# Two of the 36 samples of a token from image rows instead of gathered columns

## The edit

A second sample leaves the gathers: GpSimd fetches 34 per tile, and a buffer of the ring has 136 corners instead of 144 (the 36th sample's corners, cleared once, were multiplied and summed as well). The reduce of a tile is split in two, since the last group now has seven samples. Both samples of a chunk have their own rows, weights and places. The first sample's hats and sums are in the MLP: two stages ahead of the transposes of `x1`, three behind the second matmul, into bank 5 or 4. The second sample's are where those of the one sample were, in the attention, and VectorE adds its product to the first's. SyncE fetches both samples' rows at the beginning of the experts of the unit, ahead of that unit's front, instead of in the MLP.

```diff
-FETCHED = GP - 1
+DENSE = 2
+FETCHED = GP - DENSE
...
+STAGES = DENSE * (NB // 2)
+EARLY = 2
+DENSE_BANKS = (5, 4)
...
+        rows_b = sb("rows_b", [2 * PAD, 2, CH])
+        wts_b = sb("wts_b", [128, CH])
+        rows = (xflat[0:2 * PAD], rows_b[:, :, :])
+        place = (hT[0:2 * PAD, 1], rows_b[:, 0])
+        row_wts = (hT[:, 0], wts_b[:, :])
         hats2 = xflat[0:2 * PAD].rearrange("p a n -> p (a n)")
...
-        ring = sb("ring", [128, RING, GP * CORNERS, CG])
+        ring = sb("ring", [128, RING, FETCHED * CORNERS, CG])
...
-                            dense(now)
+                            dense((0, 1))
                         experts_front((i, j) if att else None, (p, fronts[h]) if live[h] else None, third,
-                                      2 * s + h, g if att else 0, now)
+                                      2 * s + h, g if att else 0, now if att else None, then, (p, fronts[h] + 1))
...
-                    sp.dma_start(row_d[i * NJ + j].rearrange("q (t p) -> p q t", p=TT), drow[:, :, :])\
+                    sp.dma_start(row_d[i * NJ + j].rearrange("k q (t p) -> p (k q) t", p=TT),
+                                 drow.rearrange("p k q t -> p (k q) t"))\
                         .then_inc(d_rows_out, 16)
...
             def load_rows(i, j, gd, fronts):
 
                 p, f = fronts_done(fronts)
-                sp.wait_ge(d_kept, FIRST + gd)
+                sp.wait_ge(d_kept, FIRST + DENSE * gd)
...
-                sp.dma_start(xflat[0:2 * PAD].rearrange("p a n -> p (a n)"),
-                             row_d[gd, 0:2].rearrange("a n -> (a n)").partition_broadcast(2 * PAD)).then_inc(d_rows_in, 16)
-                for dy in range(DY):
-                    sp.dma_start(row_wts[dy * CG:(dy + 1) * CG], row_d[gd, 2 + dy].partition_broadcast(CG))\
+                for k in range(DENSE):
+                    sp.dma_start(rows[k].rearrange("p a n -> p (a n)"),
+                                 row_d[gd, k, 0:2].rearrange("a n -> (a n)").partition_broadcast(2 * PAD))\
                         .then_inc(d_rows_in, 16)
+                    for dy in range(DY):
+                        sp.dma_start(row_wts[k][dy * CG:(dy + 1) * CG], row_d[gd, k, 2 + dy].partition_broadcast(CG))\
+                            .then_inc(d_rows_in, 16)
...
-                if then:
-                    i, j, gd = dense_chunk(*then)
-                    if j == 0:
-                        load_stripes(i)
-                    load_rows(i, j, gd, fronts)
...
-            def experts_front(unit, ahead, third, s, n_att, now):
+            def experts_front(unit, ahead, third, s, n_att, now, then, after):
+                if then:
+                    i, j, gd = dense_chunk(*then)
+                    if j == 0:
+                        load_stripes(i)
+                    load_rows(i, j, gd, after)
                 if ahead:
                     front(*ahead)
...
+                if then:
+                    gd = dense_chunk(*then)[2]
+                    for stage in range(EARLY):
+                        hats(gd, stage)
...
+                if then:
+                    for stage in range(EARLY, NB // 2):
+                        hats(gd, stage)
...
             def hats(gd, stage):
 
-                ks = (2 * stage, 2 * stage + 1)
-                for k in ks:
+                sample, pair = stage // (NB // 2), stage % (NB // 2)
+                if pair == 0:
+                    act.wait_ge(d_placed, FIRST + DENSE * gd + sample + 1)
+                for k in (2 * pair, 2 * pair + 1):
                     if stage:
-                        act.wait_ge(d_summed, FIRST + gd * NB + k - 1)
-                    else:
-                        act.wait_ge(d_placed, FIRST + gd + 1)
-                    act.activation(hat[k % 2], place, ACT.Abs, bias=dcol[0:2 * PAD, k:k + 1]).then_inc(d_distance, 1)
-                act.wait_ge(d_distance, FIRST + gd * NB + 2 * stage + 2)
+                        act.wait_ge(d_summed, FIRST + (DENSE * gd + sample) * NB + k - 1)
+                    act.activation(hat[k % 2], place[sample], ACT.Abs, bias=dcol[0:2 * PAD, k:k + 1]).then_inc(d_distance, 1)
+                act.wait_ge(d_distance, FIRST + DENSE * gd * NB + 2 * stage + 2)
                 act.activation(hats2, hats2, ACT.Relu, bias=dcol[0:2 * PAD, NB:NB + 1], scale=-1.0)\
                     .then_inc(d_hat_made, 1)
...
                     if now:
-                        hats(gd, q)
+                        hats(gd, NB // 2 + q)
...
                 if now:
-                    hats(gd, NT)
+                    hats(gd, NB // 2 + NT)
...
                 dve.tensor_tensor(
-                    corners, corners, wts_p.unsqueeze(2).broadcast_to([128, GP * CORNERS, CG]), ALU.mult)\
+                    corners, corners,
+                    wts_p[:, 0:FETCHED * CORNERS].unsqueeze(2).broadcast_to([128, FETCHED * CORNERS, CG]), ALU.mult)\
                     .then_inc(weighted, 1)
...
                 step.restart()
+                products = ring[:, bass.ds(t % RING, 1)].rearrange("p o e c -> p (o e) c")
+                whole = (G - 1) * P9 * CORNERS
+                step.did(dve.tensor_reduce(
+                    y[:, k % BLK % 2, 0:(G - 1) * CG].rearrange("p (g c) -> p g c", g=G - 1),
+                    products[:, 0:whole].rearrange("p (g e) c -> p g c e", g=G - 1), AX.X, ALU.add))
                 dve.tensor_reduce(
-                    y[:, k % BLK % 2].rearrange("p (g c) -> p g c", g=G),
-                    ring[:, bass.ds(t % RING, 1)].rearrange("p o (g e) c -> p (o g) c e", g=G), AX.X, ALU.add)\
+                    y[:, k % BLK % 2, (G - 1) * CG:], products[:, whole:].rearrange("p e c -> p c e"), AX.X, ALU.add)\
                     .then_inc(y_made, 1)
                 if follows(k):
                     keep_z(p * SLOTS2 + n, k - 1)
+                step.wait()
                 dve.wait_ge(y_made, FIRST + t + 1)
                 dve.sem_inc(ring_free, 1)
...
+                if then:
+                    set_places(dense_chunk(*then)[2])
...
                 normed_and_added(z, 1).then_inc(x2_made, 1)
+                if then:
+                    keep_part(*then, 0, half)
...
             def set_places(gd):
 
-                dve.wait_ge(d_rows_in, (gd + 1) * (16 * (1 + DY)))
-                step.did(dve.tensor_scalar(column_row, column_row, dcol[0:2 * PAD, NB + 1:NB + 2], 1.0, ALU.subtract, ALU.min))
-                step.wait()
-                dve.scalar_tensor_tensor(place, column_row, -1.0, stripe_row, ALU.max, ALU.add).then_inc(d_placed, 1)
-
-            def keep_part(p, f):
+                dve.wait_ge(d_rows_in, (gd + 1) * (16 * DENSE * (1 + DY)))
+                for k in range(DENSE):
+                    step.did(dve.tensor_scalar(rows[k][:, 0], rows[k][:, 0], dcol[0:2 * PAD, NB + 1:NB + 2], 1.0,
+                                               ALU.subtract, ALU.min))
+                step.wait()
+                for k in range(DENSE):
+                    dve.scalar_tensor_tensor(place[k], rows[k][:, 0], -1.0, rows[k][:, 1], ALU.max, ALU.add)\
+                        .then_inc(d_placed, 1)
+
+            def keep_part(p, f, sample, half):
 
                 gd = dense_chunk(p, f)[2]
-                dve.wait_ge(d_summed, FIRST + gd * NB + NB)
-
-                if not (isinstance(p, int) and p == 0 and f < 2):
-                    dve.wait_ge(z_made, FIRST + p * PAIR_TILES + (f - 2) // 2 * BLK + (BLK if f % 2 else PARTS[0][1]))
-                dve.tensor_tensor(part[:, f % 2], bank[0][:, 0:CH], row_wts, ALU.mult).then_inc(d_kept, 1)
+                dve.wait_ge(d_summed, FIRST + (DENSE * gd + sample + 1) * NB)
+                if sample == 0:
+
+                    if not (isinstance(p, int) and p == 0 and f < 2):
+                        dve.wait_ge(z_made, FIRST + p * PAIR_TILES + (f - 2) // 2 * BLK + (BLK if f % 2 else PARTS[0][1]))
+                    dve.tensor_tensor(part[:, f % 2], bank[DENSE_BANKS[half]][:, 0:CH], row_wts[0], ALU.mult).then_inc(d_kept, 1)
+                else:
+                    dve.wait_ge(d_kept, FIRST + DENSE * gd + sample)
+                    step.did(dve.tensor_tensor(row_wts[sample], bank[0][:, 0:CH], row_wts[sample], ALU.mult))
+                    step.wait()
+                    dve.tensor_tensor(part[:, f % 2], part[:, f % 2], row_wts[sample], ALU.add).then_inc(d_kept, 1)
...
-                if now:
-                    set_places(dense_chunk(*now)[2])
...
-                dve.wait_ge(table_out[1], STORES * per_parity(1))
-                step.did(dve.memset(ring[:, :, FETCHED * CORNERS:, :], 0.0))
-                step.restart()
...
                     if now:
-                        keep_part(*now)
+                        keep_part(*now, 1, 0)
...
-            def sum_columns(i, gd, stage):
-
+            def sum_columns(i, gd, stage, half):
+
+                sample, pair = stage // (NB // 2), stage % (NB // 2)
                 if stage == 0:
```

(87 more changed lines are left out.)

## What the kernel has to compute

```python
def dcn_core(x_proj, offset, mask_sm):                   # P = 9 samples, GROUP = 4, Cg = 32
    img = pad.reshape(N, Hin, Win, GROUP, Cg).transpose(0, 3, 1, 2, 4).reshape(N * GROUP, Hin * Win, Cg)
    ...
    samp = bilinear_sample(img, iy, ix, Hin, Win)         # 4 corners of each place, weighted
    samp = samp.reshape(N, GROUP, H, W, P, Cg)
    return jnp.einsum('nghwpc,nhwgp->nhwgc', samp, mask_sm).reshape(N, H, W, C)

def _L0_conv_ref(x, ...):
    xp = x @ w_in + b_in
    h = gelu(batch_norm(depthwise_conv3x3(x)))
    offset, mask = h @ w_off + b_off, softmax(h @ w_msk + b_msk)
    y = dcn_core(xp, offset, mask) @ w_out + b_out
    x = x + gamma1 * layer_norm(y, ln1_g, ln1_b)
    m = gelu(x @ w_fc1 + b_fc1) @ w_fc2 + b_fc2
    return x + gamma2 * layer_norm(m, ln2_g, ln2_b)

t = tokens(conv(x))
t = t + attention(layer_norm(t))                          # causal, within one image
t = t + experts(layer_norm(t))                            # two of eight, gated
```

## The kernel as it stood

| | |
|---|---|
| time, median of 3 runs | 8863.37 us (8855.81 to 8867.39) |
| profiled execution, own time | 8870.71 us |
| its span | 8868.9 us |
| busy: PE, PEld | 5270.0 us (59%), 3407.2 us (38%) |
| busy: DVE, ACT | 5564.4 us (63%), 2769.5 us (31%) |
| busy: POOL | 6556.7 us (74%) |
| chain that ended last | POOL 60%, issue 22%, PE 7%, DVE 4%, DMA 4% |
| mean granted TensorE clock | 0.78 |

### One profiled run, no edit

How to read it: one execution, slowest core, us unless ns; L and a number is a source line. 1 busy time by engine, 2 the same in 40 slices (tenths; PEclk the granted TensorE clock), 3 DMA queues, 4 the chain that set the end, 5 groups by cost and what they waited for, 6 DMA issues and landing times.

```text
span 8868.9 us, 85702 instructions
## 1 busy us (share of the span) xinstructions
PE 5270.0 (59%) x24752; PEld 3407.2 (38%) x24752; DVE 5564.4 (63%) x12091; ACT 2769.5 (31%) x6449; POOL 6556.7 (74%) x6898
## 2 busy tenths in 40 slices
PE   4456575555756476555665566654757556564566
PEld 2234353333533344333443344432434334342345
DVE  4666666666666666666576656765666666665555
ACT  2223232323323233222333233332323233232233
POOL 6777777777777777777777777777777777777771
PEclk7678787777877788777887778876878778776778
DMA  7333333232332323332232323332232323222220
GB/s 105 73 75 70 74 70 78 66 77 67 72 75 68 76 66 76 72 73 71 70 77 69 74 68 72 74 75 69 67 81 68 76 66 66 72 65 66 62 65 16
DMA packets 851881, 625.60 MB, mean 71 GB/s; under 512 B 551018, under 2 KB 734562, under 8 KB 851472
## 3 DMA queue, kind: packets, MB, share of 16 engines
q0 software_dynamic: 221200, 452.62, 20.1%
q1 hardware_dynamic: 629600, 167.72, 11.0%
q10 hardware_dynamic: 672, 0.24, 0.0%
HBM read 549.46 MB, written 70.57 MB: 70 GB/s over the span
## 4 chain that ended last, share of the span: by engine, by line
POOL 60%; issue 22%; PE 7%; DVE 4%; DMA 4%; SPq 1%; ACT 1%; POOLq 0%; DVEq 0%; another core or an unknown queue 0%; ACTq 0%
POOL ring L707 60%; DMA ring<-column_table,idx_r 3%; PE bank L1508 2%; PE bank L1544 2%; DVE y L1042 1%; PE bank L1517 1%; PE bank L1432 1%; SPq L523 1%; PE bank L1596 1%; DMA wts_r<-corner_weight 0%; PE bank L1684 0%; SPq L493 0%; DVE ring L1032 0%; PE bank L1661 0%; ACT arena L828 0%
## 5 line engine op out<-in xcount | busy, mean ns | idle before, releaser
L707 POOL DMA_INDIRECT ring<-column_table,idx_r x6860 | 6533.1, 952 | 2133.8 <-issue 2062.4
L1032 DVE TENSOR_TENSOR ring<-ring,bank 128x4608 f32<-128x4608 f32 x196 | 970.2, 4950 | 1025.5 <-POOLq L718 1024.3
L1042 DVE TENSOR_REDUCE y<-ring 128x128 f32<-128x4608 f32 x196 | 1570.9, 8015 | 16.8 <-remote 14.6
L1489 PE MATMUL bank<-ident,xn 112*128 112x112 f32 x224 | 54.9, 400 | 1720.5 <-DVE xn L968 1720.5
L1544 PEld LDWEIGHTS bank<-v,pT 112*112 112x112 f32 x6496 | 814.7, 180 | 256.6 <-issue 184.7
L1508 PE MATMUL bank<-kT,qT 128*112 128x448 f32 (+3 forms) x1792 | 819.4, 549 | 156.0 <-DVE arena L1144 149.0
L1544 PE MATMUL bank<-v,pT 112*112 112x128 f32 x6496 | 849.2, 277 | 51.4 <-DVE pT L1177 51.3
L1144 DVE TENSOR_SCALAR_CACHE_REDUCE arena<-bank 112x448 f32<-112x448 f32 x672 | 416.4, 624 | 523.0 <-PE bank L1508 493.8
L1517 PE MATMUL bank<-ident,arena 112*112 112x112 f32 x3248 | 497.2, 274 | 395.8 <-ACT arena L828 395.7
L1489 PEld LDWEIGHTS bank<-ident,xn 112*128 112x128 f32 x224 | 37.0, 217 | 1729.6 <-issue 1729.6
L1432 PE MATMUL bank<-xflat,stripes 116*128 116x448 f32 (+1 forms) x1120 | 598.7, 661 | 111.3 <-ACT xflat L790 111.3
(11 more groups left out here) (179 smaller groups left out, 7299.9 us busy)
## 6 DMA issues: line engine op xcount, KB each, us to landing
ring<-column_table,idx_r POOLq DMA_INDIRECT x6860
xflat<-dense_rows SPq DMA_DIRECT2D x56, 406.0 KB
column_table<-proj SPq DMA_DIRECT2D x196, 112.0 KB
corner_weight<-wts_s SPq DMA_DIRECT2D x56, 252.0 KB
wts_r<-corner_weight SPq DMA_DIRECT2D x196, 72.0 KB
hT<-dense_rows SPq DMA_DIRECT2D x224, 56.0 KB
tin<-tokens SPq DMA_DIRECT2D x56, 224.0 KB, 3.0
out<-xn SPq DMA_DIRECT2D x56, 224.0 KB
```

Source lines behind the costliest of these rows:

```text
L707: pool.indirect_dma_start(ring[:, r, e * CORNERS:(e + 1) * CORNERS, :].rearrange("p s c -> p (s c)"), None, source, bass.IndirectOffsetOnA ...
L1032: dve.tensor_tensor(corners, corners, wts_p.unsqueeze(2).broadcast_to([128, GP * CORNERS, CG]), ALU.mult)\
L1042: dve.tensor_reduce(y[:, k % BLK % 2].rearrange("p (g c) -> p g c", g=G), ring[:, bass.ds(t % RING, 1)].rearrange("p o (g e) c -> p (o g) ...
```

## On the chip

New time over old: 0.9842, so faster.

| | before | after |
|---|---|---|
| time, median of 8 runs each | 8863.3 us | 8721.8 us (8713.9 to 8730.8) |
| ratio, 95% interval | | 0.9842 [0.9831, 0.9853] |
| profiled execution, own time; span | 8870.7; 8868.9 us | 8711.1; 8709.3 us |
| busy: PE, DVE | 5270.0, 5564.4 us | 5889.2, 5570.4 us |
| busy: ACT, POOL | 2769.5, 6556.7 us | 3414.5, 6370.3 us |

The medians differ by 141.5 us.

What follows compares the result with a forecast made beforehand. The prediction took GpSimd's gathers to bound the kernel: 8,863 us less 246 us for 196 gathers, plus 35 us for stalls and a longer tail, gave about 8,650 us, between 8,605 and 8,770 us.

Steps and rivals of the forecast that it cites:

- 246 us off the path that sets the end: GpSimd's gathers: one in 35 goes, 196 in all at 1.257 us each, 246 us less.
- hide in VectorE's idle time in the MLP: MLP: five added stages, about 23 us unoverlapped, mostly hide beside VectorE's first norm and after the second matmul.
- allowance of 35 us: GpSimd's stalls and a longer tail: 35 us added back to the time after the 246 us saved.
- exposed sums in the units late in an image: Units late in an image have less idle time: perhaps 10 us each exposed, mostly absorbed by the ring of four tiles.
- 54 us less for the multiply: VectorE's multiply of a tile shrinks by 8 of 144 corners: 54 us less.
- 87 us for the reduce: VectorE's reduce of a tile shrinks by 8 of 144 corners: 87 us less.
- 599 us: TensorE: ten sums added per unit, 10.7 us each unit, from 598.7 us that ten sums now take for 56 units.
- The rival that was named: Every unit: 23 us exposed exceed 18.3 us idle, other engines bound, 263 us more, about 9,125 us; slower given 0.13.

## Review

### Why the prediction was right in its direction and 72 us too fast

**What the forecast had right.** It said that GpSimd's gathers bound the kernel and that 196 of 6,860 taken away are 246 us off the path that sets the end. The price came out so: with one gather per tile put back into the changed kernel, the time rose by 226 us, from 8721.8 to 8948.2 us. It said that most of the first sample's sums would hide in VectorE's idle time in the MLP. They do: VectorE now waits 233.5 us in all for those sums, 49.6 of them at the start, where it had waited 1,024 us for gathered tiles and still waits 418 us for them, and after the first 427 us GpSimd never waits longer than 0.3 us for the indices of a tile. With four fifths of those sums taken out of every MLP, the kernel got no faster (8744.7 us). How near the other engines now are to setting the pace was not tested: the chain that ended last stands 41% on GpSimd and 23% on TensorE, and stood 60% and 7% there before, so a third sample need not bring as much.

**The step that failed.** The forecast took 246 us for the gathers less an allowance of 35 us "for stalls of GpSimd and a longer tail", and looked for exposed sums in the units late in an image. The allowance is the term that was mis-sized: it came out as 87 us by the two profiled spans (105 us by the medians). The place was off too: the stalls are not late in an image but once, at the start. Before the first attention, the sums of chunks 0 and 1 stand with no other work beside them. The change doubles them, and in the profile after VectorE waits 26.3, 19.5, 23.3 and 25.6 us for four sums in a row where it had waited 23.8 and 26.9 us for two. With the smaller parts below, tiles 1 and 3 leave the ring later, and GpSimd, which has only four buffers, stands still for 26.4 and 41.3 us.

**The main cause of the measured outcome** is therefore: 196 gathers fewer on the engine that sets the pace, 246 us, of which 67.7 us are given back by these two stalls at the start. It was shown by cutting the bare sums at the start from five stages to one: the stalls fell from 67.7 to 9.5 us and the time to 8658.8 us, 63 us less. That this lies close to the 8,650 us forecast for the whole change is chance: the cut also takes away sums that the kernel before had at its start (VectorE's waits for them are 21.5 us with the cut, 94.8 us after the change and 50.7 us before it). So it shows that the bare start costs these 63 us, and not that the doubling of the sums alone does.

**The rest of the sum**, by the spans: -246.4 us for the gathers, +67.7 us of stalls, +7.3 us of waits for gathers to land (42.6 to 49.9 us), +1 us at the first gather, +10.3 us from the last gather to the end (178.5 to 188.8 us) make -160 us; the spans, 8868.9 and 8709.3 us, differ by 159.6 us. The +10.3 us are the gathers of the last eight tiles: from the last tile that VectorE waits for, it takes 526.7 us to the end before and 526.9 us after, since there GpSimd is ahead and the other engines set the pace.

**Smaller parts of the start.** The multiply of tile 3 came at 379.5 us instead of 292.1 us, 87.4 us later. Half of that, 44.1 us, are the longer waits for the sums; 16.1 us are longer waits for the fetched rows of chunks 0 and 1 (21.5 and 16.0 us instead of 11.5 and 9.9), now that both samples' rows are fetched; and 24.4 us stand ahead of tile 0. Of the second stall 22 us, from 405.1 to 427.1 us, are the fetch of the next indices, which stood behind a front's stores in SyncE's queue. The seven fronts ahead of the first tile run slower, since the store of a chunk's rows, one value at a time, has twice the values and VectorE waits for it before it writes the next chunk's: tile 0 is multiplied at 201.5 us instead of 177.1 us. With two buffers for the rows it was 181.7 us, the two stalls 54.0 instead of 67.7 us, and the kernel took 8708.7 us, 13 us less by the medians, which is hardly clear of the noise: the two profiled spans differ by 0.6 us. The Trainium skill, "DMA: Bandwidth & Descriptors", section "Rules for kernel authors", says that an access whose last dimension is not contiguous goes as one descriptor per element. The trace agrees: the packets under 512 B rose by 151,200, from 551,018 to 702,218, and 56 stores of 2,688 values more make 150,528.

**Terms beside the path.** The forecast's 54 us less for the multiply came out as 52.7 us (970.2 to 917.5); its 87 us for the reduce as 52 us (1570.9 to 1187.9 + 330.7), since the two halves take 7.75 us a tile, where the single reduce of before, 8.015 us for 4,608 values a partition, gives 7.57 us in proportion to the 4,352 that are left (an estimate). The sums on TensorE rose by 679 us, not 599 us, at 698 instead of 661 ns each. None of the three is seen to have moved the end, which the gathers set; no run varied the first two alone.

**The rival that was named**, that 23 us of sums would be exposed in each of 56 units and make the other engines the bound (9,125 us), had the right length for a chain (19.5 to 26.3 us where it stands bare) and the wrong place: it is exposed in full only for chunks 0 and 1, ahead of the first attention, where nothing stands beside it.

### What to carry to other kernels

When work is moved into the idle time of engines that wait for a slower one, look for the stretches where that idle time does not exist yet: a prologue that runs the same work with nothing beside it pays the whole chain, and a short ring hands the delay to the engine that sets the pace. An engine that sets the pace cannot make up for a stall: here 58 us of stall less at the start were 57.5 us less at the end (spans 8709.3 and 8651.8 us). And count the saving up to the last wait for that engine only: here the last 527 us kept their length.

### What the runs showed of the hardware

Most of the bare sums at the start ran at TensorE's lower clock. TensorE's timeline in the changed kernel (start us, us, instruction, idle before), one line for the two matmuls of a stage, four records in all; the first line is the first stage of the first sample, the others are the first three of the second:

```profile
239.42 3.33 PE L1469 MATMUL bank<-xflat,stripes 116*128 116x448 f32 x4 [51.82 <-ACT xflat L808]
...
265.62 3.36 PE L1469 MATMUL bank<-xflat,stripes 116*128 116x448 f32 x4 [1.83 <-ACT xflat L808]
270.81 1.77 PE L1469 MATMUL bank<-xflat,stripes 116*128 116x448 f32 x4 [1.83 <-ACT xflat L808]
274.41 1.77 PE L1469 MATMUL bank<-xflat,stripes 116*128 116x448 f32 x4 [1.83 <-ACT xflat L808]
```

and the granted clock in the two stretches around the change (stretch, its length, busy us of PE, PEld, DVE, ACT and POOL, then the granted clock, the DMA share and GB/s):

```profile
236.00:269.00 33.00, 20.40 (x24) 6.88 (x24) 2.07 (x4) 14.82 (x19) 25.07 (x27) 0.50 0.19 52
270.00:284.00 14.00, 7.65 (x16) 2.62 (x16) 0.01 (x1) 7.88 (x10) 3.63 (x4) 0.97 0.09 23
```

At 0.50, the 1.2 GHz level, a stage's four records take 3.36 us; at 0.97, the 2.4 GHz level, 1.77 us. Ahead of the first stretch TensorE had been idle for 51.8 us, and in it, busy for 20.4 of 33 us, it stayed at the lower level. A chain that hands work back and forth between ScalarE and TensorE took 5.2 us per stage in the first stretch and 3.6 us in the second. The Trainium skill, "TensorE: Matmul & The Clock Gate", section "The HAM clock gate", names the same two levels, the lower one as the default and after idle time. This trace agrees with its 0.50 behind 51.8 us of idle time. So this bare work was not only unhidden: for the most part it also ran slower than the same stages at the higher clock.
